# A decoder layer whose first attention pass runs twelve heads ahead, with its row maxima repeated over heads by on-chip transfers

## What was changed

- `LEAD` goes from 8 to 12 heads.
- ScalarE copies the turned maxima of four heads once, in one of two small buffers; a transfer on the sync queue, SBUF to SBUF, repeats them over the four heads of the query stack. TensorE waits for that transfer at heads 0, 4, 8 and 12.
- The value tiles hold heads `h` and `h + 8` as pairs `[v, 1, 0, v', 1]`, so that all 16 heads of a batch accumulate in one full PSUM bank of 2 x 256 columns; one copy, one group of turns and one normalisation serve a batch.
- The sync queue's loads for the batch after next are issued in four quarters between the repeats, and the stores of the split cross keys and the early loads of cross keys move among them.
- GpSimd's normalisation no longer waits for the store of the previous batch's queries; the wait stands in front of the split, and GpSimd makes the first part too. Its steps are at heads 8, 9 and 14 instead of 10, 11 and 15.
- In the last cross batch, turning of expert weights and the routing of block 0 start at head 6 instead of 8; the wide routing weights go to another buffer.

```diff
-LEAD = 2 * G
+LEAD = 3 * G
+FFN_T = 6
...
+            def repeat_max(x, g):
+
+                k = x.maxima_put(g) - 1
+                sp.wait_ge(max_copied, k + 1)
+                sp.dma_start(q_stack[SEL0:P, x.n, G * g:G * g + G],
+                             max_rows[k % 2][SEL0:P].unsqueeze(1).broadcast_to([SELN, G, S])).then_inc(max_put[k % 2], 16)
...
+            def quarter(i, now, nxt, far, q):
+
+                if q < 2:
+                    repeat_max(now, q + 2)
+                elif nxt:
+                    repeat_max(nxt, q - 2)
+                if i == 0:
+                    for b in (2 * q, 2 * q + 1):
+                        store_kc(b)
+                elif far:
+                    if q == 0:
+                        if far.kind.masked or far.b >= NBUF:
+                            load_keys(far)
+                    else:
+                        load_queries(far, range(3 * q - 3, 3 * q))
+                    if q == 2:
+                        load_resid(far)
+                if q == 3 and 2 <= i < 2 + NBUF:
...
+                    early = Batch(CROSS, i - 2)
+                    load_plain(early.n)
+                    load_keys(early)
...
+            order = [Batch(k, b) for k in (SELF, CROSS) for b in range(B)]
+            for g in range(2):
+                repeat_max(order[0], g)
+            for i, (now, nxt, far) in enumerate(zip(order, order[1:] + [None], order[2:] + [None, None])):
+                for q in range(4):
+                    quarter(i, now, nxt, far, q)
...
             def norm_rows(x):
...
                 if x.kind.masked:
                     after(pool, s.x_turned, f)
-                    after(pool, s.qc_stored, 16 * f)
...
             def split_query(x):
                 s, f = sems["self"], x.b
 
+                after(pool, s.qc_stored, 16 * f)
                 pool.wait_ge(s.qc_ready, f + 2)
+                nc.gpsimd.tensor_copy(qc_parts[:, 0], qc[:]).then_inc(s.qc_step, 1)
...
                     for i in range(G):
-                        mm = nc.tensor.matmul(pv_bank[32 * i:32 * i + VW, 0:qs], values[:, b, kt, G * g + i],
+                        mm = nc.tensor.matmul(pv_bank[32 * i:32 * i + 2 * VW, m * S:m * S + qs],
+                                              values[:, b, kt, G * m + i, VW * late:VW * late + 2 * VW],
                                               probs[k.name][:, g % 2, i, at:at + qs],
-                                              start=(c == 0), stop=(c == k.nkt - 1))
+                                              start=(c == 0 and g == 0), stop=(c == k.nkt - 1 and g == NG - 1))
...
             def batch(now, fin, nxt):
                 for t in range(H):
                     if t % G == 0:
-                        pe.wait_ge(max_put, now.maxima_put(t // G))
+                        maxima_in_place(pe, now, t // G)
...
             def copy_outputs(x, g):
+
                 s = sems[x.kind.name]
-                act.wait_ge(s.pv_full, x.b * NG + (g + 1))
-                nc.scalar.copy(o_t[:, g], pv_bank[:, 0:S]).then_inc(s.ot_ready, 1)
-
-            def put_max(x, g):
+                if g == NG - 1:
+                    act.wait_ge(s.pv_full, x.b * NG + NG)
+                    nc.scalar.copy(o_t[:].rearrange("p m q -> p (m q)"), pv_bank).then_inc(s.ot_ready, 1)
+
+            def copy_max(x, g):
 
                 act.wait_ge(sems[x.kind.name].max_turned, x.b * NG + (g + 1))
-                nc.scalar.copy(q_stack[SEL0:P, x.n, G * g:G * g + G],
-                               misc[SEL0:P, 0:S].unsqueeze(1).broadcast_to([SELN, G, S])).then_inc(max_put, 1)
+                k = x.maxima_put(g) - 1
+                after(act, max_put[k % 2], 16 * (k // 2))
+                nc.scalar.copy(max_rows[k % 2][SEL0:P], misc[SEL0:P, 0:S]).then_inc(max_copied, 1)
```

More of the change, by code:

```diff
@@ L34 @@
 VW = HD + 1
+HALF = H // 2
+VPAIR = 3 * VW
 PARTS = 3
@@ L61 @@
 N_STACK = TERMS + PARTS
-N_CONST = 6
+N_CONST = 3
 PADE = 32
@@ L193, in decoder_layer @@
         qk_parts = [prep_kc(PARTS * S).bitcast(BF16).rearrange("p (a t) -> p a t", a=PARTS) for _ in range(PART_BUFS)]
-        kc_parts = [prep(PARTS * SC // 2).bitcast(BF16).rearrange("p (a t) -> p a t", a=PARTS) for _ in range(B)]
+        kc_parts = [carve(PARTS * SC // 2).bitcast(BF16).rearrange("p (a t) -> p a t", a=PARTS)
+                    for carve in (B - 2) * (prep,) + 2 * (prep_kc,)]
         assert prep_early.at <= 2 * G * (CROSS.width - SELF.width)
@@ L217, in decoder_layer @@
         w_t = [v_early(BLK)[0:ER], raw(BLK)[0:ER]]
-        last_kc = Carve(buffer_of(kc_region, (B + B - 1) % NBUF))
-        w_wide = [last_kc(BLK) for _ in range(W_BUFS)]
+        wide_at = Carve(wide_region)
+        w_wide = [wide_at(BLK) for _ in range(W_BUFS)]
         silu_g = [late(BLK) for _ in range(2)]
@@ L229, in decoder_layer @@
         neg_max = sb("neg_max", [P, NQT, P], BF16)
-        o_t = sb("o_t", [P, NG, S])
-        sum_inv = sb("sum_inv", [P, NQT, H])
+        max_rows = [w[:].bitcast(BF16) for w in (wq_by_dim, wk_by_dim)]
+        o_t = sb("o_t", [P, NG // 2, S])
+        sum_inv = sb("sum_inv", [P, NQT * HALF, 2])
         att = sb("att", [P, NQT, D])
@@ L244, in decoder_layer @@
         x_res = sb("x_res", [P, NQT, D])
-        xn_t = sb("xn_t", [P, S])
+        xn_t = att_t
         qc = sb("qc", [P, S])
         qc_rest = sb("qc_rest", [P, S])
-        zeros = sb("zeros", [P, S])
         qc_parts = sb("qc_parts", [P, PARTS, S], BF16)
-        top8 = sb("top8", [P, NBT, 8])
-        tie = [sb(f"tie{n}", [P, NBT, PADE + ET]) for n in range(2)]
-        r_col = sb("r_col", [P, 4, NBT])
+        top8 = raw(NBT * 8).rearrange("p (n e) -> p n e", n=NBT)
+        tie = [raw(NBT * (PADE + ET)).rearrange("p (n e) -> p n e", n=NBT) for _ in range(2)]
+        r_col = raw(4 * NBT).rearrange("p (a n) -> p a n", a=4)
         zero_w = [sb(f"zero_w{n}", [P, NBT]) for n in range(2)]
@@ L306, in decoder_layer @@
         alibi_loaded, plain_loaded = [sem(f"alibi_loaded{n}") for n in range(NBUF)], sem("plain_loaded")
-        max_put = sem("max_put")
+        max_copied, max_put = sem("max_copied"), [sem(f"max_put{n}") for n in range(2)]
         wt_turned, wt_read = sem("wt_turned"), sem("wt_read")
@@ L433, in load_plain, with spread_queries @@
                 sp.dma_start(kc_stack[AUG0:P, n], a["k_plain"]).then_inc(plain_loaded, 16)
-            def spread_queries(dst, parts_d, b, s):
-                for t in range(TERMS):
+            def spread_queries(dst, parts_d, b, s, terms):
+                for t in terms:
                     part = parts_d[b, t // PARTS].rearrange("(d h) t -> d (h t)", d=HD)
@@ L457, in load_cross_kv @@
[L457 to L473, removed]
+                load_resid(Batch(SELF, b))
@@ new lines, in load_queries @@
+            def load_queries(x, terms):
+                s = sems[x.kind.name]
+                if x.kind.masked:
+                    after(sp, s.s2_full, SELF.nb2 * (x.b - 2))
+                    spread_queries(q_stack[:, x.n], qks_d[:, 0], x.b, s.loaded[x.n], terms)
+                else:
+                    if x.b < NBUF:
+                        sp.wait_ge(sems["self"].s2_full, SELF.nb2 * (B + x.b - NBUF + 1))
+                    after(sp, s.s2_full, CROSS.nb2 * (x.b - 2))
+                    sp.wait_ge(sems["self"].qc_stored, 16 * (x.b + 1))
+                    spread_queries(q_stack[:, x.n], qc_d, x.b, s.loaded[x.n], terms)
@@ new lines, in load_resid @@
+            def load_resid(x):
+                s = sems[x.kind.name]
+                after(sp, s.y_added, x.b - 2)
+                if x.kind.masked:
+                    rows = x_rows[x.b]
+                else:
+                    if x.b < NBUF:
+                        sp.wait_ge(sems["self"].y_added, B + x.b - NBUF + 1)
+                    sp.wait_ge(sems["self"].x_stored, 16 * (x.b + 1))
+                    rows = x1_d.rearrange("(b n p) d -> b p n d", b=B, p=P)[x.b]
+                sp.dma_start(resid[:, x.n], rows).then_inc(s.res_loaded[x.n], 16)
@@ new lines, in load_gate_up, with load_down @@
+            def load_gate_up(half):
+                sp.wait_ge(sems["cross"].s2_full, CROSS.nb2 * (B - 2))
+                rows = slice(half * I, (half + 1) * I)
+                gu = a["L0_ffn_gate_up_proj"][0:ER].rearrange("(e two) (g i) d -> two g i e d", two=2, g=2)
+                sp.dma_start(wg_raw[rows], gu[half, 0]).then_inc(raw_loaded, 16)
+                sp.dma_start(wu_raw[rows], gu[half, 1]).then_inc(raw_loaded, 16)
+            def load_down():
+                sp.dma_start(wd_raw.rearrange("p e (two i) -> p (e two) i", two=2),
+                             a["L0_ffn_down_proj"].rearrange("e n i -> n e i")).then_inc(raw_loaded, 16)
@@ new lines, in _, with load_x2, store_out @@
+            x2_rows = x2_d.rearrange("(j n p) d -> j p n d", n=NBT, p=P)
+            out_rows = out.rearrange("b (n p) d -> (b n) p d", p=P).rearrange("(j n) p d -> j p n d", n=NBT)
+            def load_x2(j):
```

(113 more changed lines are left out.)

166 lines of the change are left out of this document (85 added, 81 removed).

## The program it belongs to

```python
# B, S, SC, D, H, HD = 8, 256, 512, 128, 16, 8
qkv = x @ W_qkv
attn = softmax(q @ k.T / sqrt(8) + alibi_bias)          # per head, masked where key < query
x = layernorm(x + (attn @ v) @ W_out)
Q, K, V = x @ Wq + bq, ctx @ Wk + bk, ctx @ Wv + bv
x = layernorm(x + softmax(Q @ K.T / sqrt(8)) @ V @ Wo + bo)
scores = softmax(x @ classifier_weight.T)                # 40 experts, 8 of them pass x through
topk_idx = top_k(scores + correction_bias, 6)
for e in range(32):
    gate, up = split(x @ Wgu[e].T)
    out += w[e] * (silu(gate) * up) @ Wd[e].T
x = layernorm(x + out)
```

## Baseline

| | |
|---|---|
| time, median of 3 (lowest to highest) | 624.22 us (618.36 to 624.70) |
| the profiled execution: time, span | 624.08 us, 622.3 us |
| TensorE busy | 553.3 us, 89% |
| VectorE busy | 455.5 us, 73% |
| ScalarE busy | 371.9 us, 60% |
| GpSimd busy | 126.1 us, 20% |
| HBM read, written | 55.39 MB, 11.27 MB |
| first score matmul of the self stage, of the cross stage | at 54.6 us, 202.4 us |
| last widening copy of maxima | at 416.2 us |

### Its profile

One profiled execution on the slowest core, in us unless ns is written; L12 is line 12 of the kernel. 1 busy time (PEld: TensorE's weight loads), 2 busy tenths in 40 slices (PEclk: granted clock), 3 DMA queues, 4 the chain that ended last, 5 costly groups with the idle time before them and its releaser, 6 DMA issues.

```text
span 622.3 us, 11786 instructions
## 1 busy us (share of the span) xinstructions
PE 553.3 (89%) x4161; PEld 311.7 (50%) x4161; DVE 455.5 (73%) x1290; ACT 371.9 (60%) x682; POOL 126.1 (20%) x296
## 2 busy tenths in 40 slices
PE   4975887878888999999999999997999999999994
PEld 3753665656565455444545445464444444444441
DVE  2979776567667987878878888776558677776754
ACT  2542876667678788888888888885242242243220
POOL 1553133343334422202112020220010000000000
PEclk9986999789799999999999999999999999999998
DMA  8888868786532215152442508500431522513410
GB/s 188 202 191 176 204 147 184 178 182 162 151 68 66 48 32 113 41 115 58 85 94 47 116 18 135 128 11 6 171 108 57 183 71 77 163 53 106 152 35 17
DMA packets 45228, 67.43 MB, mean 108 GB/s; under 512 B 6450, under 2 KB 32218, under 8 KB 42458
## 3 DMA queue, kind: packets, MB, share of 16 engines
q1 hardware_dynamic: 42898, 62.55, 41.6%
q0 software_dynamic: 1280, 3.67, 2.0%
q10 hardware_dynamic: 992, 0.46, 0.3%
HBM read 55.39 MB, written 11.27 MB: 107 GB/s over the span
## 4 chain that ended last, share of the span: by engine, by line
PE 40%; issue 29%; ACT 12%; DMA 9%; DVE 6%; POOL 3%; SPq 0%; POOLq 0%; DVEq 0%; ACTq 0%
PE banks L774 12%; PE banks L755 8%; ACT q_region L1080 8%; PE banks L738 7%; DMA qc_d<-qc_parts 6%; PE banks L790 2%; ACT p_region L1069 2%; DMA qks_d<-kc_region 2%; ACT o_t L1075 1%; PE banks L800 1%; PE banks L784 1%; PE banks L758 1%; PE banks L812 1%; DMA kc_region<-in_ctx 1%; PE banks L795 1%
## 5 line engine op out<-in xcount | busy, mean ns | idle before, releaser
L1069 ACT ACTIVATE p_region<-banks 128x512 f32<-128x512 f32 (+1 forms) x384 | 193.2, 565 | 42.7 <-PE banks L758 21.0
L1243 DVE TENSOR_REDUCE row_max<-banks 128x1 f32<-128x512 f32 x256 | 160.5, 682 | 26.8 <-PE banks L738 22.7
L1238 DVE CUSTOM_DVE_ANT_0 banks<-banks,mask_qk 128x256 f32<-128x256 f32 (+1 forms) x256 | 84.8, 385 | 39.9 <-PE banks L738 37.5
L755 PE MATMUL banks<-q_region,kc_region 128*128 128x256 bf16 x512 | 96.8, 272 | 5.2 <-ACT p_region L1069 4.3
L1136 ACT ACTIVATE kc_region<-banks 128x512 f32<-128x512 f32 x64 | 38.2, 597 | 103.7 <-PE banks L967 103.6
L738 PE MATMUL banks<-kc_region,q_region 96*128 96x512 bf16 x256 | 97.4, 381 | 0.7 <-DVE row_max L1243 0.7
L1080 ACT CAST q_region<-banks 32x1024 bf16<-32x1024 f32 x64 | 64.3, 1004 | 25.0 <-PE banks L784 24.1
L1424 DVE TENSOR_TENSOR kc_region<-kc_region,banks 128x512 f32<-128x512 f32 x64 | 43.9, 687 | 43.5 <-PE banks L970 31.8
L755 PEld LDWEIGHTS banks<-q_region,kc_region 128*128 128x128 bf16 x512 | 48.3, 98 | 41.4 <-ACT p_region L1069 13.1
L774 PE MATMUL banks<-p_region,v_cross 128*9 128x256 f32 x1024 | 67.5, 382 | 0.0
L955 PE MATMUL banks<-kc_region,ks_region 128*128 128x512 f32 x128 | 65.3, 593 | 0.0
(11 more groups left out here) (149 smaller groups left out, 768.7 us busy)
## 6 DMA issues: line engine op xcount, KB each, us to landing
kc_region<-wt_d SPq DMA_DIRECT2D x128, 128.0 KB, 2.9
kc_region<-kc_d SPq DMA_DIRECT2D x24, 384.0 KB
q_region<-qks_d SPq DMA_DIRECT2D x72, 64.0 KB
ks_region<-qks_d SPq DMA_DIRECT2D x24, 192.0 KB
q_region<-qc_d SPq DMA_DIRECT2D x72, 64.0 KB
qks_d<-kc_region SPq DMA_DIRECT2D x16, 192.0 KB, 5.7
kc_d<-prep_region SPq DMA_DIRECT2D x8, 384.0 KB, 8.6
kc_region<-in_k_plain SPq DMA_DIRECT2D x3, 896.0 KB
```

Source lines behind the costliest of these rows:

```text
L755: mm = nc.tensor.matmul(bank[:, at:at + qs], k_stack[:, n, h, kt * P:(kt + 1) * P], q_stack[:, n, h, 0:qs], start=True, stop=not k.masked)
L1069: nc.scalar.activation(probs[k.name][:, g % 2, h % G, at:at + size], pass2_bank(x, fill)[:, 0:size], ACT.Exp).then_inc(s.p_ready, 1)
L1238: red = nc.vector.tensor_tensor_reduce(out=scores, in0=scores, in1=mask_qk[:].rearrange("p n k -> p (n k)")[:, 0:keys], scale=-1.0, scalar ...
L1243: red = nc.vector.tensor_reduce(row_max[:, j, h:h + 1], pass1_bank(x, fill)[:, at:at + keys], AX_X, ALU.max, negate=True)
```

## Measured

Slower: a run takes 4.2% more time than it did.

The changed kernel took 649.38 us (median of 4, 646.37 to 651.94) against 624.46 us for the kernel before: 1.0424 times as long, 95% interval 1.0363 to 1.0485. It is slower by 25 us; 29 us less had been forecast.

A forecast was written before the change was run, and what follows sets the result against it. No engine alone was taken to bound the cross batches, but order, with ScalarE's widening copy making TensorE wait; self batches had GpSimd's query-store wait. Gains 14 + 14 + 5 - 4 = 29 us gave 595 us, range 578 to 613 us.

The forecast's parts named there:

- In order behind 2 MB of early cross keys some land late: Sync queue, at the start and in three batches: some repeats land late behind early cross key loads, costing 4 us.
- The strongest way to the other side: Repeats queue behind loads, 3 us per self batch; cross stage stays VectorE/TensorE bound; about 640 us; slower by over 1%: 0.06.
- the forecast's other terms: Gains of 14 us in the self batches and 5 us behind the last cross batch.
- The self batches were to gain 1.8 us each: Self stage: query-store wait moves off GpSimd's normalisation and ScalarE gains 3.4 us a batch; 1.8 us a batch, 14 us.
- The cross batches were to give 1.7 us each: Cross stage: VectorE and TensorE let half of ScalarE's 3.4 us through, 1.7 us a batch, 14 us over eight.
- the 3.4 us counted: ScalarE time taken from every batch: 4 x 0.63 us from shorter maxima copies plus 0.9 us from fewer output copies.
- Routing and weights two to four heads earlier: Behind the last cross batch, where TensorE was idle 4.7 of 22.4 us: earlier routing and weight turning gain 5 us.

## Review

### Why the prediction was wrong

The main cause of the slowdown is that the row maxima now come by a transfer of 64 KB within SBUF (a repeat), and that in the self stage these repeats land late, because large loads are outstanding when they are issued. With the repeats replaced by ScalarE's copy and nothing else, the self stage ended 26.6 us earlier; with the repeats kept and the same loads merely moved and cut in pieces, the kernel took 625.76 instead of 649.38 us. The profiled execution is 27.3 us longer than before, which come together so: 9.2 us lost in the self stage without any transfer, 26.6 us more by the transfers there, 7.4 us won in the cross stage and 1.1 us behind it. The forecast had 14 us won, 4 us lost, 14 us and 5 us won.

- Failed step: "In order behind 2 MB of early cross keys some land late: 4 us back, at the start and in three batches." The places were right, the size was not. The four repeats, at the start and in three batches, took 11.44, 11.50, 15.43 and 12.34 us, and TensorE stood still 13.2, 6.7, 9.0 and 7.5 us for them, where the forecast gave each 1 us. In the three batches TensorE reached these heads some 5 us after the repeat was issued, while the 2048 KB ahead of it alone need 12.4 us at the 169 GB/s measured there (an estimate). Over the self stage the transfers cost 26.6 us.
- Part of that cost is no waiting at all, and the forecast had no term for it. Between the first and the eighth self store the changed kernel took 15.2 us longer than the same kernel with ScalarE's copy (168.47 against 153.27 us). TensorE was busy 7.1 us longer in it, 121.07 against 114.02 us for nearly as many matmuls, at a mean granted clock of 0.88 against 0.97; only the other 8.2 us are idle time. Before the change it was 120.44 us at 0.94, so the copy in the changed kernel had won there what the transfers took back.
- "In order" was not the reason either: with the repeats issued by ScalarE on its own queue, the four late ones took 11.4 to 16.0 us, and the kernel 664.97 us.
- The strongest way to the other side, repeats late in every self batch at 3 us each and nothing gained in the cross stage, was the right one in kind for the self stage. But the delay came in lumps, and the cross stage did gain. With the forecast's other terms it gives 624 - 14 - 5 + 24 = 629 us, not the 640 us stated, so that 640 us lies nearer to the measured time is luck.
- The self batches were to gain 1.8 us each, since GpSimd's normalisation no longer waits for the previous query store and ScalarE has less to do. The wait did go, and no gain came. GpSimd's split of the queries, now one step longer and one head earlier, stands ahead of its split of the next maxima, and TensorE waited 19.5 instead of 5.6 us for these. Even with ScalarE's own copy back, the self stage ended 9.2 us later than before the change; with the query split one head later as well, 2.6 us later. So in place of a gain of 14 us there was a loss of 9.2 us, 6.6 us of it by the place of the query split; what the remaining 2.6 us are is open.
- The cross batches were to give 1.7 us each, 14 us. The steady batches gave 1.2 us (26.53 to 25.32), and the stage 7.4 us in all. That the widening copy on ScalarE stretches the batch was right: with copy and issue of the transfer both on ScalarE the batch was 26.55 us, with the widening copy 26.78 us. The size was off, and the output copies saved, 0.9 of the 3.4 us counted, gave nothing by themselves, nor did twelve heads ahead.
- Routing and weights two to four heads earlier were to give 5 us, for the time that TensorE was idle around the end of the last cross batch. From the last cross store to the end 1.1 us were gained, and in that stretch TensorE stood still no less than before, 5.1 against 4.7 of 22.4 us. TensorE's turn of the routing weights moved ahead together with the routing, from head 15 to head 13, and waited for VectorE's last routing step there as long as before, 3.62 against 3.63 us. In the chain of waits of after, VectorE's steps of routing and its copies of turned weights alternate from 446.0 to 455.6 us, just ahead of that turn.

The start shows the main cause by itself: the first batch's rows were stored at 101.15 us against 89.53 us. With ScalarE's copy in the same kernel it was 89.72 us, and with the first repeats ahead of the loads 94.66 us.

### What to carry to other kernels

A small transfer on the critical path can cost what is outstanding on the DMA engines when it is issued, and not its own median of 2 to 3 us: 11 to 15 us here behind about 2 MB, 5 to 10 us where the loads were cut in pieces of under 0.5 MB. Put it ahead of large loads, or cut these in pieces; another queue did not help here. And before a copy on an engine is replaced by a transfer, count for each stage the time that the consumer needs from the copy to the use. Seven heads of the cross stage, an estimated 11 us (7/16 of 25.3 us), hid the transfer and won 1.2 us a batch. Seven heads of the self stage did not: with small pieces TensorE was through them some 5 us after ScalarE's copy began, and the matmul behind the transfer started 8.3 us after it.

### What the runs showed of the hardware that was not expected

A 64 KB transfer within SBUF, issued on ScalarE's queue while the sync queue had about 2 MB outstanding, took 14.3 to 16.0 us; behind these loads on their own queue it took 11.5 to 15.4 us. The profile counts 9216 more packets and 4.2 MB more on ScalarE's queue when the 64 repeats go there, so one repeat is 144 packets of about 456 bytes. Whether such a transfer waits for its turns on the DMA engines or where transfers are prepared is not told by the traces and stays open.

Issuing such a transfer held the issuing engine 0.60 us, on the sync queue as on ScalarE's, so that ScalarE gained nothing over its 1004 ns copy when it issued the transfer itself.

Between the landing of a repeat by the profile and the first matmul that uses it, another 2.30 us passed in a self batch of the kernel with small pieces and the late query split, for which the profile names no cause. For the repeat of 11.50 us in the changed kernel it was 0.05 us (142.24 to 142.29 us).
